# A three-layer cross network on eight cores: the first two selections, their copy and product in halves, and another order of the work around them

## The edit

The selections of t = -1 and t = 0 of chunk one, the copy of the base and the first product are each done in two halves of 256 columns, in four PSUM banks (the two halves of one selection in different banks). Warm-up is 33 matmuls, with three more after the third selection. Three selections are issued ahead instead of five, and two after the first layer-1 step. VectorE casts the 0/1 matrix of t = 1, GpSimd those of t = 2 and 3. The layer-1 weights are loaded and symmetrised in parts of 1, 1, 2 and 3 groups instead of 1, 2, 2 and 2, the first directly behind the matrix of t = 0. ScalarE copies the base ahead of its second cast. VectorE takes the products of t = 1 to 4 ahead of the residues of chunk two, which stood behind t = 1.

```diff
--- before.py
+++ after.py
@@ -29,7 +29,7 @@
 REST_ROW = 64
 ROWS_HL = REST_ROW + F
 SEL = F + SPT * PT - 1
-W0_PARTS = [(0, 1), (1, 3), (3, 5), (5, 7)]
+W0_PARTS = [(0, 1), (1, 2), (2, 4), (4, 7)]
 
 
 TILE = 128
@@ -59,15 +59,17 @@
 V_OPS = [sum(PIECES[i][1] for _, i in V_STEPS[:k]) for k in range(len(V_STEPS) + 1)]
 RING = 3
 W2_LOADS = [(i, min(i + 2, NG)) for i in range(0, NG, 2)]
-WARM, WARM_COLS = 40, 128
+WARM, WARM_GAP, WARM_COLS = 33, 3, 128
 
 
 SHIFTED = [(0, t) for t in range(-1, PT)] + [(1, t) for t in range(-1, PT)]
 SHIFT_AT = {item: u for u, item in enumerate(SHIFTED)}
-AHEAD = 5
-SEL_PARTS = [(-1, 0), (0, 1), (1, 4)]
+AHEAD = 3
+SEL_PARTS = [(-1, 0), (0, 1), (2, 4)]
+SEL_BY_DVE = (1, 2)
 SEL_BY_ACT = (4, PT)
-SYM_AFTER = [[], [], [0, 1, 2, 3]]
+SYM_AFTER = [[], [0], [1, 2, 3]]
+SPLIT = [(0, -1), (0, 0)]
 X_PARTS = [(0, SEL + N // 2), (SEL + N // 2, SEL + N)]
 X1L_AT = {(1, 1): 1}
 Y1_AT = {(2, 1): 1}
@@ -151,6 +153,8 @@
         rest_ready = sem("rest_ready")
         sel_ready = sem("sel_ready")
         sel_act_ready = sem("sel_act_ready")
+        sel_dve_ready = sem("sel_dve_ready")
+        half_full = sem("half_full")
         shift_full = sem("shift_full")
         base_ready = sem("base_ready")
         w0_loaded = [sem(f"w0_loaded{i}") for i in range(len(W0_PARTS))]
@@ -197,6 +201,9 @@
         def shift_bank(k, t):
             return shift_banks[SHIFT_AT[k, t] % len(shift_banks)]
 
+        def split_bank(t, half):
+            return (Sbank if t == 0 else l1bank) if half else shift_bank(0, t)
+
         def cols_of(k):
             return slice(k * BW, (k + 1) * BW)
 
@@ -243,16 +250,27 @@
             def shift(k, t):
 
                 u = SHIFT_AT[k, t]
+                if (k, t) in SPLIT:
+                    pe.wait_ge(sel_ready, 2 * (SPLIT.index((k, t)) + 1))
+                    for half in range(2):
+                        at = slice(half * HW, (half + 1) * HW)
+                        if t < 0:
+                            pe.wait_ge(rest_ready, half + 1)
+                        pe.matmul(split_bank(t, half)[0:ROWS, at], sel[:, t + 1, :], xhl[:, at],
+                                  start=True, stop=True).then_inc(shift_full if half else half_full, 1)
+                    return
                 if t < 0:
                     pe.wait_ge(rest_ready, (k + 1) * HEADS // NB)
                 if k == 0 and t in [a for a, _ in SEL_PARTS]:
                     pe.wait_ge(sel_ready, 2 * ([a for a, _ in SEL_PARTS].index(t) + 1))
+                if (k, t) == (0, SEL_BY_DVE[0]):
+                    pe.wait_ge(sel_dve_ready, 2)
                 if (k, t) == (0, SEL_BY_ACT[0]):
                     pe.wait_ge(sel_act_ready, 2)
                 if u >= len(shift_banks):
                     was = SHIFTED[u - len(shift_banks)]
                     if was[1] < 0:
-                        pe.wait_ge(base_ready, was[0] + 1)
+                        pe.wait_ge(base_ready, was[0] + 2)
                     else:
                         pe.wait_ge(z_ready, was[0] * PT + was[1] + 1)
                 r = rows_of(max(t, 0))
@@ -341,12 +359,14 @@
             keep_warm(vbank[0], WARM)
             for item in SHIFTED[:AHEAD]:
                 shift(*item)
+            keep_warm(vbank[2], WARM_GAP)
             todo = SHIFTED[AHEAD:]
             for k in range(NB):
                 for t in range(PT):
                     layer1(k, t)
-                    if todo:
-                        shift(*todo.pop(0))
+                    for _ in range(1 if k or t else 2):
+                        if todo:
+                            shift(*todo.pop(0))
             for j, i in STEPS:
                 scores(j, i)
                 if (j, i) in SUM_AT:
@@ -368,6 +388,12 @@
             def head_x(part):
                 at = slice(part * HW, (part + 1) * HW)
                 act.activation(xhl[0:F, at], xrow[:, SEL + part * HW:SEL + (part + 1) * HW], ACT.Copy).then_inc(head_ready, 1)
+
+            def copy_half_base(half):
+
+                at = slice(half * HW, (half + 1) * HW)
+                act.wait_ge(shift_full if half else half_full, 1)
+                act.activation(base[:, at], split_bank(-1, half)[0:ROWS, at], ACT.Copy).then_inc(base_ready, 1)
 
             def copy_base(k):
                 act.wait_ge(shift_full, SHIFT_AT[k, -1] + 1)
@@ -422,8 +448,9 @@
             head_x(1)
             act.wait_ge(gap_ready, 2)
             act.activation(sel_out(0, *SEL_BY_ACT), sel_in(*SEL_BY_ACT), ACT.Copy).then_inc(sel_act_ready, 1)
+            copy_half_base(0)
+            copy_half_base(1)
             act.activation(sel_out(REST_ROW, *SEL_BY_ACT), sel_in(*SEL_BY_ACT), ACT.Copy).then_inc(sel_act_ready, 1)
-            copy_base(0)
             act.wait_ge(x_loaded[1], 16)
             head_x(2)
             head_x(3)
@@ -457,11 +484,23 @@
 
             def products(k, t):
                 r = rows_of(t)
-                if t == 0:
-                    dve.wait_ge(base_ready, k + 1)
+                if k and t == 0:
+                    dve.wait_ge(base_ready, 3)
                 dve.wait_ge(shift_full, SHIFT_AT[k, t] + 1)
                 dve.tensor_tensor(z[0:r, t, cols_of(k)], shift_bank(k, t)[0:r, :], base[0:r, cols_of(k)],
                                   ALU.mult).then_inc(z_ready, 1)
+
+            def half_product(half):
+
+                at = slice(half * HW, (half + 1) * HW)
+                dve.wait_ge(base_ready, half + 1)
+                if half:
+                    dve.wait_ge(shift_full, SHIFT_AT[0, 0] + 1)
+                else:
+                    dve.wait_ge(half_full, 2)
+                op = dve.tensor_tensor(z[0:ROWS, 0, at], split_bank(0, half)[0:ROWS, at], base[0:ROWS, at], ALU.mult)
+                if half:
+                    op.then_inc(z_ready, 1)
 
             def rest_x1(k):
                 dve.wait_ge(x1h_ready, k + 1)
@@ -526,12 +565,17 @@
             dve.wait_ge(x_loaded[0], 16)
             rest_x(0)
             rest_x(1)
-            products(0, 0)
-            products(0, 1)
+            dve.wait_ge(gap_ready, 2)
+            dve.tensor_copy(sel_out(0, *SEL_BY_DVE), sel_in(*SEL_BY_DVE)).then_inc(sel_dve_ready, 1)
+            dve.tensor_copy(sel_out(REST_ROW, *SEL_BY_DVE), sel_in(*SEL_BY_DVE)).then_inc(sel_dve_ready, 1)
+            half_product(0)
+            half_product(1)
+            for t in range(1, 5):
+                products(0, t)
             dve.wait_ge(x_loaded[1], 16)
             rest_x(2)
             rest_x(3)
-            for t in range(2, PT):
+            for t in range(5, PT):
                 products(0, t)
             for t in range(4):
                 products(1, t)
```

## The computation

```python
x0 = xk = inputs                                   # (512, 39, 16) float32
for W in [f0, f1, f2]:                             # (39*39,128), (128*39,128), (128*39,128)
    b, f, d = x0.shape
    g = xk.shape[1]
    z = einsum('bfd,bgd->bfgd', x0, xk).reshape(b, f * g, d)
    cur = einsum('bpd,pm->bmd', z, W)
    outs.append(cur); xk = cur
return concatenate(outs, axis=1).sum(axis=-1)      # (512, 384)
```

## Baseline

| what | value |
|---|---|
| time, median of 3 (lowest to highest) | 90.75 us (90.69 to 90.76) |
| the profiled execution: its time, its span on the slowest core | 90.54 us, 88.8 us |
| busy in that span: TensorE / VectorE / ScalarE / GpSimd | 85.0 / 67.2 / 51.6 / 63.5 us |
| TensorE busy from 30.00 to 80.31 us | 50.31 of 50.31 us |
| share of TensorE in the chain that ended last | 91% |
| the 40 warm-up matmuls | from 1.00, 4.45 us |
| third layer-1 step of chunk one starts | 10.02 us |
| first matmul of layer 2 starts to be worked on | 22.70 us |

### Its profile

How to read it: one execution, slowest core, us unless ns; L and a number is a source line. 1 busy time by engine, 2 the same in 40 slices (tenths; PEclk the granted TensorE clock), 3 DMA queues, 4 the chain that set the end, 5 groups by cost and what they waited for, 6 DMA issues and landing times.

```text
span 88.8 us, 1640 instructions; the slowest of 8 cores (87.7 to 88.8 us)
## 1 busy us (share of the span) xinstructions
PE 85.0 (96%) x498; PEld 64.6 (73%) x498; DVE 67.2 (76%) x216; ACT 51.6 (58%) x161; POOL 63.5 (72%) x72
## 2 busy tenths in 40 slices
PE   5999999999999999999999999999999999999980
PEld 5965355544788887887888888788788888878660
DVE  4429956775097997999798698699699868899521
ACT  3662569700688478288378658837828847921310
POOL 1288699999228988958867878886985896897000
PEclk9999999999999999999999999999999999999999
DMA  1989999999993000000000000000000000000010
GB/s 29 175 215 253 324 319 317 329 344 312 353 361 136 0 4 0 0 0 15 0 0 0 11 0 0 0 0 0 4 0 0 0 0 0 0 4 7 0 29 8
DMA packets 3521, 7.88 MB, mean 89 GB/s; under 512 B 682, under 2 KB 1130, under 8 KB 3384
## 3 DMA queue, kind: packets, MB, share of 16 engines
q1 hardware_dynamic: 3460, 7.69, 28.4%
q10 hardware_dynamic: 52, 0.08, 0.2%
HBM read 7.67 MB, written 0.10 MB: 88 GB/s over the span
## 4 chain that ended last, share of the span: by engine, by line
PE 91%; DVE 4%; ACT 2%; issue 1%; POOL 0%; DVEq 0%; POOLq 0%
PE vbank L298 9%; PE vbank L299 9%; PE vbank L300 9%; PE sbank L296 8%; PE sbank L295 8%; PE sbank L294 7%; PE Sbank L268 7%; PE l1bank L268 5%; PE vbank L322 5%; PE Sbank L316 3%; PE vbank L296 3%; PE vbank L295 3%; PE vbank L294 3%; PE l1bank L335 3%; PE vbank L335 2%; PE vbank L259 2%
## 5 line engine op out<-in xcount | busy, mean ns | idle before, releaser
L511 DVE SCALAR_TENSOR_TENSOR acc<-vbank,xcol,acc 128x128 f32<-128x128 f32 x168 | 46.0, 343 | 6.4 <-PE vbank L300 6.0
L410 ACT ACTIVATE prod<-sbank,xcol 128x128 f32<-128x128 f32 x128 | 36.4, 370 | 16.6 <-PE sbank L296 16.4
L575 POOL TENSOR_TENSOR prod<-prod,prod 128x512 f32<-128x512 f32 x24 | 31.1, 1294 | 6.9 <-ACT prod L410 3.9
L298 PE MATMUL vbank<-w1h,x1l 128*128 128x512 f32 (+1 forms) x37 | 15.6, 420 | 0.0
L299 PE MATMUL vbank<-w1h,x1h 128*128 128x512 f32 (+1 forms) x37 | 14.1, 380 | 0.0
L300 PE MATMUL vbank<-w1l,x1h 128*128 128x512 f32 (+1 forms) x37 | 14.1, 380 | 0.0
L565 POOL TENSOR_TENSOR w1l<-w1raw,w1h 128x512 fp32r<-128x512 f32 (+1 forms) x10 | 12.1, 1259 | 0.7 <-ACT w1h L366 0.7
L294 PE MATMUL sbank<-w1h,x1h 128*128 128x512 f32 x29 | 11.7, 404 | 0.0
L296 PE MATMUL sbank<-w1h,x1l 128*128 128x512 f32 x29 | 11.4, 393 | 0.0
L295 PE MATMUL sbank<-w1l,x1h 128*128 128x512 f32 x29 | 11.4, 392 | 0.0
L588 POOL TENSOR_TENSOR prod<-prod,acc 128x256 f32<-128x256 f32 x7 | 5.2, 738 | 4.7 <-DVE acc L511 4.7
(11 more groups left out here) (66 smaller groups left out, 110.3 us busy)
## 6 DMA issues: line engine op xcount, KB each, us to landing
w1raw<-w SPq DMA_DIRECT2D x9, 256.0 KB, 7.7
w2raw<-w SPq DMA_DIRECT2D x4, 512.0 KB, 13.7
xd<-xdiag SPq DMA_DIRECT2D x1, 1280.0 KB, 11.8
w0pair<-w SPq DMA_DIRECT2D x3, 256.0 KB, 5.8
w2raw<-w SPq DMA_DIRECT2D x1, 448.0 KB, 15.9
w1raw<-w SPq DMA_DIRECT2D x1, 192.0 KB, 8.5
xcol<-xcols SPq DMA_DIRECT2D x1, 156.0 KB, 8.9
w0pair<-w SPq DMA_DIRECT2D x1, 128.0 KB, 2.7
```

The source lines that it names most:

```text
L298: pe.matmul(out, l, wh, start=True, stop=False)
L410: op = act.activation(out[:, e * M:(e + 1) * M], sbank[k % RING][:, e * M:(e + 1) * M], ACT.Copy, scale=xcol[:, j * F + f + e:j * F + f + ...
L511: op = dve.scalar_tensor_tensor(a, src, x, a, ALU.mult, ALU.add)
L575: pool.tensor_tensor(p[:, :], o[:, :], p[:, :], ALU.add).then_inc(adds_done[j], 1)
```

## Forecast, written ahead of the run

Bound where the change acts by the chain of short steps handing layer 1's first product to TensorE, which is then nearly always busy. 0.9 + 0.35 - 0.47 = about 0.8 us gained, giving 89.95 us, range 89.5 to 90.5.

## Measured

The edit cost 1.5% of the run time.

The changed kernel takes 92.98 us (median of six runs, 91.55 to 93.42) against 90.75 us before. The ratio is 1.0148, with a 95% interval of 1.0105 to 1.0192: about 1.5% slower, not faster. Every ratio in this document is taken over the runs within 1.5% of the fastest of their kernel (here 91.55, 91.94 and 92.69 us); the other three, at about 93.4 us, had late cores at a granted clock of 1.00 as well, so medians of all runs stand beside the ratios.

What follows compares the result with a forecast made beforehand.

Steps and rivals of the forecast that it cites:

- the seven warm-up matmuls that were taken out: Head of the kernel: about 0.11 us each, said to hold the first selection back; removed as part of the 0.9 us.
- the way to the other side: Early layer 1: TensorE keeps the slow pace two steps more, 1.7 us lost, 91.65 us; slower given 0.08.
- the moved residues: VectorE, chunk two: 1.29 us of residues no longer ahead of the third product, freeing 0.35 us.
- The head start: Before layer 1: fewer warm-up matmuls and overlapping halves start the first layer-1 matmul at about 6.55 us, 0.9 us earlier.
- The two added selections: Layer 1: two selections that ran in the gap now run inside TensorE's full stretch, costing 0.47 us.
- The short lead: Chunk two: selections one step less ahead leave each product some 0.25 us of slack; small stalls possible, none summed.
- The 0.35 us in front of the third step: Third layer-1 step: began at 10.02 us where 9.65 was possible; moving chunk two's residues frees 0.35 us.

## Review

### Why the prediction was wrong

The forecast was 89.95 us, a gain of 0.8; the kernel took 92.98 us against 90.75 (ratio 1.0148, 1.0105 to 1.0192). Two steps failed: the warm-up matmuls were taken out at no cost, and the residues were moved as work of a fixed length.

**Main cause: the seven warm-up matmuls that were taken out.** The forecast booked them as time that held the first selection back, and so as pure gain. They also bring TensorE to full pace. With 33 instead of 40 of them, some cores of an execution run at half pace up to 10 us and later: a weight load (the loading of a matmul's fixed matrix into TensorE) takes 0.32 instead of 0.18 us, a layer-1 step in the chain 1.71 instead of 0.86 us, and the span is about 90 us instead of 88 to 89. The time is that of the slowest of eight cores, so one such core sets it. Two runs show it from both sides. In the kernel before, with only the warm-up cut to 33, the time was 92.20 us against 90.77 (ratio 1.0123, 1.0042 to 1.0203). In the changed kernel with GpSimd's work moved out of VectorE's way, putting the 40 back brought the median from 91.98 to 90.62 us, and all 80 spans below 89 us. So the cost is about 1.4 us. The gain that it was to buy is hardly there: in the profiled executions of this last pair, layer 1 started at 6.55 to 7.01 us with 33 warm-up matmuls and at 6.59 to 7.18 us with 40, on average over the cores 0.07 us apart. The half pace is traced in these variants; the one profiled execution of the changed kernel itself had no core at half pace beyond 7.5 us, and that its later runs had some is concluded from the variants. Nor is half pace always a late start: in the kernel before with 33, one core had weight loads of 0.18 us from 5.39 to 6.78 us, after its matmuls had stood still for 1.11 us and, in between, for 0.56 us, and it was back at 0.32 us at 8.63 us.

The forecast did name this as the way to the other side, 1.7 us lost if TensorE kept the slow pace through two more layer-1 steps, at 91.65 us, and gave a slower kernel 0.08. Its mechanism was right and its size near: with GpSimd's wait, the spans of cores at half pace were some 1.5 to 2.1 us longer than those of the others. What failed is that it was left a side way, while the sum had it at nothing. The trace before already showed seven of eight cores loading weights at 0.32 us at 5.13 us, that is, still at half pace near the end of the warm-up, which left little margin for taking out 0.8 us of it.

The Trainium skill (TensorE: Matmul & The Clock Gate, Part 1) says of this that "the default state is throttled, and activity releases the throttle", and that the point of release moves from run to run. The traces agree: with 33 warm-up matmuls cores of one execution reached 0.18 us per weight load at 4.7 us or only at 10.5 us.

**Second cause: the moved residues ran into GpSimd.** The forecast treated VectorE's two instructions for the residues of chunk two as a fixed 1.29 us that could be moved to where VectorE has time. That number was itself a sign of waiting: the same work took 0.75 to 0.81 us on six of the eight cores, and 1.29 us on the profiled one, where GpSimd was symmetrising layer-1 weights from 7.13 to 8.96 us beside it. In its new place, at 10.3 us, it met GpSimd's residues of the layer-2 weights, and took 2.69 us on the one late core of the profiled execution; TensorE waited 1.29 us for it. With GpSimd made to wait for it, it took 0.75 or 0.76 us on every core, no span was above 90.3 us (91.5 without that wait), and the median fell from 92.98 to 91.98 us; with the residues put back in their old place instead, it fell to 91.79 us. A core at half pace reaches these residues at about 12 us, when GpSimd is in full swing; that the spans of 90.9 to 91.5 us are both costs added is concluded from this and was not traced. The changed kernel with 40 warm-up matmuls and without GpSimd's wait was not run, so how the loss divides between the two causes is known only for this order of removing them.

The Trainium skill (SBUF — State Buffer, section Who interferes with whom) states that a VectorE instruction with two inputs in SBUF contends with a GpSimd instruction that reads SBUF, and calls the contention on their shared ports "an exclusive lock". The trace agrees: the two residues took 1.28 and 1.48 us beside GpSimd instructions of 1.27 and 1.45 us (0.42 us for the first of them on a core where they did not meet), while products that read one operand from PSUM kept 0.69 us there.

**The head start was right, and is mostly given back.** Forecast: layer 1 starts 0.9 us earlier, from the shorter warm-up and from selection, copy and product in halves. On core 1, which was disturbed neither before nor after, it started 0.87 us earlier, at 6.53 instead of 7.40 us.

**The two added selections were right.** The forecast charged 0.47 us for two selections that now stand inside layer 1; that core's layer 1 lasted 15.58 instead of 14.84 us, 0.74 more, of which two selections at 0.235 us are 0.47.

**The short lead was seen but not charged.** The remaining 0.27 us are waits of TensorE for the products of chunk two, since selections are issued one step less ahead. The forecast spoke of possible small stalls and put none into the sum; with GpSimd's wait and one selection more ahead, layer 1 was 0.28 us shorter, and the two of its ten runs that had no late core took 90.0 and 90.36 us, near the forecast (all ten: median 91.66). That needed two changes that the forecast did not have.

**The 0.35 us in front of the third step was right as a mechanism.** The forecast had TensorE waiting that long for the residues ahead of the third layer-1 step. With only the residues moved and everything else as before, the kernel took 90.19 instead of 90.72 us (ratio 0.9961, 0.9928 to 0.9994). But that wait existed only on cores where the residues were slow; core 1 had none before, and there the term is zero. So its sum is 0.87 - 0.47 - 0.27 = 0.13 us, which is what layer 2 started earlier (22.11 instead of 22.24 us). With both causes taken out (GpSimd's wait, 40 warm-up matmuls) the change is worth as little: 90.62 us, ratio 0.999 (0.998 to 1.0).

### What to carry to other kernels

Warm-up matmuls are no padding: look on every core at when the weight loads become short, and take none out unless the slowest core has room, since one core at half pace sets the time of all; and ask how much earlier the first real work would start without them. Before moving a VectorE instruction with two SBUF operands, look at what GpSimd does in the new place on every core, and order the two with a semaphore if they can meet. Work that starts earlier because something else was put off is a gain only less what was put off: measure from the start of the stage to the start of the next.

### What the runs showed of the hardware that was not expected

The granted clock of the records is no safe test of the pace here. It read 1.00 (the level of 2.4 GHz) from 7 to 8 us on a core whose first layer-1 step took 2.05 us and whose weight loads took 0.32 us; on one core of the kernel before with 33 warm-up matmuls it read 0.50 (the level of 1.2 GHz) from 8 to 10 us, with the same 0.32 us, and on another core of that execution 1.00, again with 0.32 us. The durations tell it in all three. Cores of one program differ: in the kernel with 33 warm-up matmuls and GpSimd's wait, six cores were at 0.18 us per weight load by 7.4 us and two only after 10 us. And of two instructions that collide both get longer: GpSimd's weight residues went from 1.27 us to 1.45 beside VectorE's, which went from 0.75 us for the two to 2.69. GpSimd's symmetrising collides in the same way: in the kernel before, one such instruction took 0.97 us beside VectorE's residues, against 0.73 us for the next one.
